# Start and end of a three-layer interaction network: load order, bank use and the place of four steps

### What is the reference?

```python
h = x                                   # (512, 32, 32)
for i, (W, b) in enumerate(zip((W0, W1, W2), (b0, b1, b2))):   # 128, 128 and 1 outputs
    z = jnp.einsum('bhd,bmd,ohm->bod', h, x, W.reshape(O, H, F))
    z = jax.nn.relu(z + b[None, :, None])
    if i < n_layers - 1:
        h, direct = (z[:, :half, :], z[:, half:, :])           # half of 128
    else:
        direct = z
    directs.append(direct)
return jnp.sum(jnp.concatenate(directs, axis=1), axis=-1)      # (512, 129)
```

### What was edited?

All early loads go through one queue, that of SyncE, weights of layer 0 first, and the first chunk's load is cut in two; the first chunk's products are made and contracted tile by tile, straight from the loaded fields. Layer 0 of chunk 1 goes into `spare`, not `acc0`, and so is contracted without waiting for chunk 0 to be taken out of `acc0`. Chunks 0 and 1 split fewer tiles. The low parts of the weights are made by GpSimd, not VectorE. ScalarE takes out layer 1 of chunk 0 earlier (before granule 1 of chunk 1, not after granule 3). Layer 1 of the last chunk goes into `acc0`, and waits for that bank and not for `acc1`; at the end VectorE takes out the last direct rows and sums them in two parts.

```diff
 RING = 5
 SPLIT = (3, 2, 3, 2, 3)
+OPENING_SPLIT = ((0, 0, 0, 2, 2), (3, 2, 2, 2, 3))
 MOST = max(SPLIT)
 LAYER1 = ((0, 0), (1, 0), (0, 1), (1, 1))
 LEAVE1_AFTER = RING - 2
 U_AFTER = 3
+def split(i, j):
+    return OPENING_SPLIT[i][j] if i < len(OPENING_SPLIT) else SPLIT[j]
 def granule(i, j):
...
     def number(i, j):
         return granule(i, j) - (i == last)
+    def splits_to(i, j):
+        return sum(split(a, b) > 0 for a in range(i + 1) for b in range(a == last, GRANULES) if a < i or b <= j)
     with ExitStack() as ctx:
         def sb(name, shape, dt=F32):
...
                 cols = slice(p * BLOCKS * FIELDS, (p + 1) * BLOCKS * FIELDS)
                 sp.dma_start(xt[:, p % 2, :], x_cols[:, cols]).then_inc(xt_loaded[p % 2], 16)
-            load_near(0)
+            def load_w1(half):
+                some = slice(half * T1 // 2, (half + 1) * T1 // 2)
+                sp.dma_start(w1s[:, some, :], w1[:, some, :]).then_inc(w1_loaded[half], 16)
+            sp.dma_start(w0a[:, :, :], w0_straight).then_inc(w0_loaded, 16)
+            sp.dma_start(w0b[:, :, :], w0_mirrored).then_inc(w0_loaded, 16)
+            sp.dma_start(xn[:, 0, 0:NEAR + 1, :].rearrange("p t c -> p (t c)"),
+                         x_near[0:P, 0:(NEAR + 1) * CHUNK]).then_inc(opening_loaded, 16)
+            sp.dma_start(xn[:, 0, NEAR + 1:, :].rearrange("p t c -> p (t c)"),
+                         x_near[0:P, (NEAR + 1) * CHUNK:]).then_inc(xn_loaded[0], 16)
+            sp.dma_start(b0s[:, :], b0).then_inc(b0_loaded, 16)
             load_near(1)
+            load_w1(0)
+            load_w1(1)
             load_far(0)
             sp.dma_start(b1s[:, :], b1).then_inc(small_loaded, 16)
             sp.dma_start(w2s[:, :], w2).then_inc(small_loaded, 16)
...
         @block.tensor
         def _(pe):
...
-            def layer0(n, split):
-                mm = contract(n, acc0, tiles(w0a, 0), tiles(w0_hi, 0), tiles(w0_lo, 0), split, (True, False))
-                return mm
-            def layer1(n, j, split):
+            def layer0(i, acc):
+                contract(i, 0, acc, tiles(w0a, 0), tiles(w0_hi, 0), tiles(w0_lo, 0), (True, False))
+            def layer1(i, j, acc):
                 first = (j - 1) * GROUP
-                contract(n, acc1, tiles(w1s, first), tiles(w1_hi, first), tiles(w1_lo, first), split,
+                contract(i, j, acc, tiles(w1s, first), tiles(w1_hi, first), tiles(w1_lo, first),
                          (j == 1, j == GRANULES - 1)).then_inc(granule_done, 1)
+            def whole_stack(acc):
+                pe.matmul(acc[:, :], w0a[0:FIELDS, GROUP, :], first_stack[:, :], start=False,
+                          stop=True).then_inc(granule_done, 1)
...
             pe.wait_ge(w0_summed, 1)
-            layer0(0, 0)
+            for t in range(GROUP):
+                if t < GROUP - 1:
+                    pe.wait_ge(opening_ready, t + 1)
+                else:
+                    pe.wait_ge(prod_ready, 1)
+                pe.matmul(acc0[:, :], w0a[:, t, :], prod[:, 0, t, :], start=t == 0, stop=False)
             pe.wait_ge(stack_prod_ready, 1)
-            pe.matmul(acc0[:, :], w0a[0:FIELDS, GROUP, :], first_stack[:, :], start=False, stop=True).then_inc(granule_done, 1)
+            whole_stack(acc0)
             for i in range(chunks):
-                if i < last:
-                    pe.wait_ge(h1_ready, 6 * (i + 1))
-                    pe.wait_ge(direct0_ready, i + 1)
-                    if i == 0:
-                        pe.wait_ge(w_hi_ready, 1)
+                if i == 0:
+                    layer0(0, spare)
+                    pe.wait_ge(stack_prod_ready, 2)
+                    whole_stack(spare)
+                elif i < last:
+                    left = i + 1 if i > 1 else 1
+                    pe.wait_ge(h1_ready, 6 * left)
+                    pe.wait_ge(direct0_ready, left)
+                    if i == 1:
                         pe.wait_ge(w_lo_ready, 2)
-                    layer0(number(i, 0), SPLIT[0])
-                    pe.wait_ge(stack_lo_ready, i + 1)
+                    layer0(i, acc0)
+                    pe.wait_ge(stack_lo_ready, i)
                     pe.matmul(acc0[:, :], w0_hi[0:3 * FIELDS, GROUP, :], stack[:, :], start=False,
                               stop=True).then_inc(granule_done, 1)
-                if i:
+                if i == last:
+                    pe.wait_ge(h1_ready, 6 * chunks)
+                    pe.wait_ge(direct0_ready, chunks)
+                elif i:
                     pe.wait_ge(h2_ready, i)
                     pe.wait_ge(direct1_ready, i)
                 for j in range(1, GRANULES):
                     if i == 0 and j in (1, 3):
-                        pe.wait_ge(w_hi_ready, 2 + j // 2)
-                        pe.wait_ge(w_lo_ready, 3 + j // 2)
-                    layer1(number(i, j), j, SPLIT[j])
+                        pe.wait_ge(w1_loaded[j // 2], 16)
+                    if i == 0 and j == 3:
+                        pe.wait_ge(w_lo_ready, 4)
+                    layer1(i, j, acc0 if i == last else acc1)
...
                     if i == last and j == 2:
                         pe.wait_ge(final_loaded, 32)
-                        turn(0, pairs, acc0)
+                        turn(0, pairs)
             pe.wait_ge(v_ready, pairs - 1)
             layer2(pairs - 1)
             pe.wait_ge(z2_ready, 1)
             pe.matmul(fields4[:, 0:4], z2[:, :], pick_bs[:, :], start=True, stop=True).then_inc(z2_final, 1)
-            turn(1, pairs + 1, h1[0][:, 0, :])
+            turn(1, pairs + 2)
         @block.vector
         def _(dve):
...
             def layer0(n, i):
                 dve.wait_ge(xn_loaded[i % XN_RING], near_loads(i))
-                dve.wait_ge(fields4_ready, i + 1)
+                dve.wait_ge(fields4_ready, i)
                 multiply(n, xn[:, i % XN_RING, NEAR:, :], fields4[:, :])
+            def opening():
+                dve.wait_ge(opening_loaded, 16)
+                for t in range(GROUP):
+                    if t == 1:
+                        dve.wait_ge(xn_loaded[0], 16)
+                    dve.tensor_tensor(prod[:, 0, t, :], xn[:, 0, NEAR + t, :], xn[:, 0, X4, :],
+                                      ALU.mult).then_inc(opening_ready if t < GROUP - 1 else prod_ready, 1)
...
-            def w1_lo_half(half):
-                some = slice(half * T1 // 2, (half + 1) * T1 // 2)
-                dve.wait_ge(w_hi_ready, 2 + half)
-                dve.tensor_tensor(w1_lo[:, some, :], w1s[:, some, :], w1_hi[:, some, :].bitcast(F32),
-                                  ALU.subtract).then_inc(w_lo_ready, 1)
             dve.wait_ge(w0_loaded, 32)
             dve.tensor_tensor(w0a[:, :, :], w0a[:, :, :], w0b[:, :, :], ALU.add).then_inc(w0_summed, 1)
-            layer0(0, 0)
-            dve.tensor_tensor(first_stack[:, :], xn[0:FIELDS, 0, STACK, :], fields4[0:FIELDS, :],
+            opening()
+            dve.tensor_tensor(first_stack[:, :], xn[0:FIELDS, 0, STACK, :], xn[0:FIELDS, 0, X4, :],
                               ALU.mult).then_inc(stack_prod_ready, 1)
+            mid = slice(FIELDS, 2 * FIELDS)
             dve.wait_ge(w_hi_ready, 1)
-            dve.tensor_tensor(w0_lo[:, :, :], w0a[:, 0:GROUP, :], w0_hi[:, 0:GROUP, :].bitcast(F32),
-                              ALU.subtract).then_inc(w_lo_ready, 1)
-            mid = slice(FIELDS, 2 * FIELDS)
             dve.tensor_tensor(w0_hi[mid, GROUP, :], w0a[mid, GROUP, :], w0_hi[mid, GROUP, :].bitcast(F32),
                               ALU.subtract).then_inc(w_lo_ready, 1)
             for i in range(chunks):
                 if i < last:
                     layer0(number(i, 0), i + 1)
+                if i == 0:
+                    dve.wait_ge(granule_done, 1)
+                    dve.tensor_tensor(first_stack[:, :], xn[0:FIELDS, 1, STACK, :], fields4[0:FIELDS, :],
+                                      ALU.mult).then_inc(stack_prod_ready, 1)
+                elif i < last:
+                    if i == 1:
+                        dve.wait_ge(h1_ready, 6 * 2)
+                        dve.wait_ge(direct0_ready, 2)
                     rows = slice(0, 3 * FIELDS)
                     dve.tensor_tensor(spare[rows, :], xn[rows, (i + 1) % XN_RING, STACK, :], fields4[rows, :],
                                       ALU.mult).then_inc(stack_prod_ready, 1)
-                if i == 0:
-                    w1_lo_half(0)
                 for j in range(1, GRANULES):
                     which, far = LAYER1[j - 1]
                     dve.wait_ge(h1_ready, 6 * i + (6 if which else 2))
...
-                    if i == 0 and j == 1:
-                        w1_lo_half(1)
...
+            dve.wait_ge(direct1_ready, chunks - 1)
+            sum_direct(pairs, slice(HALF, P), slice(0, 1))
+            dve.wait_ge(granule_done, number(last, 4) + 1)
+            dve.tensor_scalar(direct[HALF:P, CHUNK:PAIR], acc0[HALF:P, :], b1s[HALF:P, :], 0.0,
```

(125 more changed lines are left out.)

2 lines of the change are left out of this document (1 added, 1 removed).

### What did one profiled run look like?

How to read it: one execution, slowest core, us unless ns; L and a number is a source line. 1 busy time by engine, 2 the same in 40 slices (tenths; PEclk the granted TensorE clock), 3 DMA queues, 4 the chain that set the end, 5 groups by cost and what they waited for, 6 DMA issues and landing times.

```text
span 552.9 us, 5170 instructions
## 1 busy us (share of the span) xinstructions
PE 515.4 (93%) x1864; PEld 343.5 (62%) x1864; DVE 439.0 (79%) x278; ACT 435.5 (79%) x517; POOL 481.3 (87%) x163
## 2 busy tenths in 40 slices
PE   0568899999999999999999999999999999999985
PEld 0145566666666666676666766666666667666653
DVE  0498779888888888888888988888888988888731
ACT  1368888888888888888889888888888788888831
POOL 0079989999999999999999999999999999999970
PEclk9979799999999999999999999999999999999997
DMA  8824355434444555444445554443455544432000
GB/s 331 312 92 151 137 190 201 178 137 184 142 148 183 199 191 190 146 166 138 155 186 191 199 184 148 172 155 132 180 200 190 200 155 150 161 116 87 0 1 19
DMA packets 13130, 88.39 MB, mean 160 GB/s; under 512 B 2096, under 2 KB 4272, under 8 KB 4912
## 3 DMA queue, kind: packets, MB, share of 16 engines
q1 hardware_dynamic: 12384, 86.35, 43.0%
q10 hardware_dynamic: 720, 1.70, 0.9%
HBM read 87.79 MB, written 0.26 MB: 159 GB/s over the span
## 4 chain that ended last, share of the span: by engine, by line
PE 89%; DVE 3%; ACT 3%; DMA 2%; issue 2%; ACTq 0%; DVEq 0%
PE acc L196 35%; PE acc L205 17%; PE acc L202 17%; PE acc L201 17%; PE spare L225 2%; DVE prod L282 2%; DMA w0b<-in_w_mirrored 2%; PE acc L253 1%; ACT h L393 1%; ACT hi L377 1%; ACT h L389 0%; DVE sums L297 0%; ACT h L406 0%; DVE w_lo L313 0%; PE acc L241 0%
## 5 line engine op out<-in xcount | busy, mean ns | idle before, releaser
L369 POOL TENSOR_TENSOR lo<-prod,hi 128x1536 fp32r<-128x1536 f32 (+1 forms) x159 | 481.1, 3062 | 54.6 <-ACT hi L377 53.8
L377 ACT ACTIVATE hi<-prod 128x1536 fp32r<-128x1536 f32 (+1 forms) x159 | 208.7, 1312 | 69.7 <-DVE prod L282 66.9
L201 PE MATMUL acc<-hi,w_hi 128*128 128x512 f32 x413 | 227.7, 551 | 0.0
L196 PE MATMUL acc<-prod,w1s 128*128 128x512 f32 x384 | 188.5, 600 | 6.2 <-ACT h L406 6.2
L202 PE MATMUL acc<-hi,w_lo 128*128 128x512 f32 x413 | 163.4, 396 | 0.0
L282 DVE TENSOR_TENSOR prod<-xn,h 128x2048 f32<-128x2048 f32 x64 | 146.4, 2288 | 14.3 <-PE acc L205 8.6
L282 DVE TENSOR_TENSOR prod<-xf,h 128x2048 f32<-128x2048 f32 x64 | 145.2, 2282 | 3.9 <-PE acc L205 2.9
L205 PE MATMUL acc<-lo,w_hi 128*128 128x512 f32 x413 | 122.3, 396 | 0.0
L202 PEld LDWEIGHTS acc<-hi,w_lo 128*128 128x128 f32 x413 | 78.4, 190 | 49.8 <-issue 38.6
L201 PEld LDWEIGHTS acc<-hi,w_hi 128*128 128x128 f32 x413 | 78.4, 190 | 49.8 <-issue 32.6
L196 PEld LDWEIGHTS acc<-prod,w1s 128*128 128x128 f32 x384 | 71.5, 191 | 48.3 <-issue 31.5
(11 more groups left out here) (33 smaller groups left out, 140.2 us busy)
## 6 DMA issues: line engine op xcount, KB each, us to landing
xn<-in_x_near SPq DMA_DIRECT2D x32, 1536.0 KB, 6.3
xf<-in_x_far SPq DMA_DIRECT2D x32, 1024.0 KB, 5.2
xt<-in_x_cols SPq DMA_DIRECT2D x16, 128.0 KB, 4.9
w1s<-in_w ACTq DMA_DIRECT2D x2, 512.0 KB, 15.5
w0a<-in_w_straight ACTq DMA_DIRECT2D x1, 320.0 KB, 7.7
w0b<-in_w_mirrored ACTq DMA_DIRECT2D x1, 320.0 KB, 11.8
out<-res SPq DMA_DIRECT2D x1, 258.0 KB, 2.7
idents<-in_ident SPq DMA_DIRECT2D x1, 64.0 KB, 16.7
```

The lines of the kernel that those rows point to most:

```text
L196: mm = pe.matmul(acc[:, :], w[t], prod[:, place, t, :], start=closes[0] and t == split, stop=closes[1] and not split and t == GROUP - 1)
L201: pe.matmul(acc[:, :], w_hi[t], hi[:, place, t, :], start=False, stop=False)
L369: pool.tensor_tensor(lo[:, n % RING, some, :], prod[:, n % RING, some, :], hi[:, n % RING, some, :].bitcast(F32), ALU.subtract).then_inc(l ...
L377: act.activation(hi[:, n % RING, some, :], prod[:, n % RING, some, :], ACT.Copy).then_inc(hi_ready, 1)
```

### How long did it take before?

| what | value |
| --- | --- |
| median of 3 runs | 554.17 us |
| the profiled execution, its time / its span | 554.71 us / 552.9 us |
| TensorE matmul busy (PE) | 515.4 us (93%) |
| GpSimd busy (POOL) | 481.3 us (87%) |
| VectorE busy (DVE) | 439.0 us (79%) |
| ScalarE busy (ACT) | 435.5 us (79%) |
| DMA, mean rate | 159 GB/s |

### What did the forecast say?

TensorE was taken to set the steady pace, so only the two ends could gain: 8.5 + 7 + 2.6 - 1.5 + 1.8, about 18 us, turning 554 into 536 us, range 531 to 543.

### Did it help?

Faster: a run takes 2.9% less time than it did.

The changed kernel takes 537.16 us (median of 4 runs, 536.36 to 539.03) where the kernel before takes 553.61 us (4 runs): a ratio of 0.9712, 95% interval 0.9686 to 0.9739. It is 16.4 us faster. The profiled execution took 536.36 us, its span is 534.3 us.

A forecast was written before the change was run, and what follows sets the result against it.

The forecast's parts named there:

- The start: Before the first matmul: weights and fields first in one queue bring it from 16.13 to 7 to 8 us, 8.5 us won.
- Layer 0 of chunk 1 in the idle bank: Between layer 0 of chunks 0 and 1: contracted while ScalarE makes hidden rows, winning 7 of TensorE's 8.68 us idle.
- The earlier take-out of chunk 0's layer 1: Before chunk 1's layer 1: removes TensorE's 4.63 us wait, less 2 us possibly taken back; 2.6 us won.
- a wait at chunk 2's layer 0: TensorE may wait there, as that layer hangs on a longer ScalarE queue; may take back 2 us.
- Ten more unsplit tiles: Ten more tiles in full precision on TensorE, 0.94 us for each such tile, lose 1 to 2 us.
- The end: At the kernel's end: the 1.53 us wait goes and a shorter tail gives some tenths; 1.8 us won.
- The way to the other side: TensorE's slow passes last through chunks 0 and 1, some 33 us of work nearly doubles: 563 us; slower given 0.03.

### Why was the prediction right in size and wrong about the bank?

The main cause of the 16.4 us is an earlier start of the chain that runs through VectorE and ScalarE in the first two chunks, and fewer instructions in it; TensorE follows that chain until about 60 us. The largest single part is the order of the loads: with the weights put back on a second queue beside 12 KB rows of the first chunk, they landed at 12.96 us instead of 4.6, and the kernel took 544.4 us against 538.6 for the changed kernel in the same set of runs.

Point by point, with 538.6 us as the changed kernel's time:

- **The start, put at 8.5 us: right in kind, about 1 us too large.** It was to come from the weights landing first. In the traces the first matmul moves from 16.13 to 8.25 us and ScalarE's first take-out from 23.62 to 14.86, 8.8 us. It has two parts: the load order, 5.8 us by the run just told, and the products made tile by tile, 1.6 to 1.9 us by the marks of that run (first matmul at 14.53 us with the weights landing as late as before), not by a run of their own. The prediction let 640 KB of weights and 768 KB of fields land by 4.3 us, at the 331 GB/s of the first 12 us; the queue had moved 1.41 MB only by 6 us, at 235 GB/s. From run to run the first load varies: in six other traces with the changed kernel's loads the first matmul came at 9.85 to 10.27 us, so that 8.25 was the exception.
- **Layer 0 of chunk 1 in the idle bank, put at 7 us: this step failed.** The idle time ahead of it did shrink from 8.68 to 1.57 us, which is what the prediction read off. But with that layer put back into its old bank the kernel took 539.1 us, against 538.6: the bank by itself is worth nothing that can be told. The traces show two reasons. With the old bank TensorE waits 4.92 us and not 8.68, because ScalarE takes chunk 0 out in 4.7 us instead of 8.5: the weights' high parts and a split no longer stand in between. So 3.8 us of the gap went by the order of ScalarE's queue (no run undid that by itself). And the borrowed bank brings a wait of its own: VectorE stands still 5.15 us until ScalarE has emptied it, and behind that TensorE waits 3.71 us one layer later; both are gone with the old bank, but VectorE then stands still at other places, 5.6 us in all, and chunk 3 is reached at 60.94 instead of 61.39 us. The idle time of an engine was counted as time won, though other engines set the pace. No run kept the bank without VectorE's wait.
- **What stood in its place: VectorE and ScalarE.** With the low parts of the weights put back on VectorE (2.34 us of layer 1's between two products) the kernel took 541.2 us, 2.6 us more. The prediction had the move to GpSimd nowhere in its sum.
- **The earlier take-out of chunk 0's layer 1, put at 2.6 us: right in size, 2.6 us** (541.3 us with the take-outs of chunks 0 to 2 back in their old place). The reason given for the rest was wrong. The prediction took 2 us off for a wait at chunk 2's layer 0 behind a longer queue of ScalarE; what is left stands ahead of chunk 1's layer 1, 3.28 or 3.71 us by the trace, and ScalarE's queue was not too long: it stood idle for 5.04 us behind a sum that VectorE makes two products later. Taking that wait away won nothing either (538.7 us); TensorE began the layer without a wait and stood still 2.15 us ahead of chunk 3's layer 0 instead.
- **Ten more unsplit tiles, put at a loss of 1 to 2 us: not seen.** The prediction gave the price of an unsplit tile, 0.94 us, and none of a split one. With seven of the ten split again the time was 538.4 us, the same. TensorE's shorter work is met by a wait of 3.19 us for GpSimd, which must make the low parts of the weights first; the two cannot be told apart here.
- **The end, put at 1.8 us: right, 2.3 us by the marks** (lead at the last chunk's layer 0 16.25 us, at the end 18.6). The wait of 1.53 us is gone, and the store is issued some 0.5 us sooner after the last granule. No run tested this alone.
- **The way to the other side, slow passes through chunks 0 and 1: a part of it is there.** Eight passes take 5.5 to 6.2 us at the start and 3.70 us in the next layer, so the slow stretch ended with the first layer and not after two chunks. But it came back behind waits. After 3.28 us of standing still four passes took 1.95 us at a granted clock of 1.00; after 3.71 us, in another run of the same kernel, they took 3.75 us at a clock of 0.52 in that stretch, about the lower of the two levels, 1.2 GHz. From the end of chunk 2's layer 0 to that of chunk 3's it then took 22.3 us instead of 19.9. This goes with the spread of the changed kernel: its three runs with a mean granted clock of 0.997 took 536.4 to 537.6 us, its two at 0.990 and 0.992 took 539.5 and 539.3. The Trainium skill (TensorE: Matmul & The Clock Gate, Part 1) says that the clock is at the lower level after the engine has idled and that the point at which it rises varies from run to run; the two traces agree, with 0.52 behind the wait of 3.71 us and with 5.46 and 6.18 us for the eight first passes.

The sum: 5.8 (load order), about 1.8 (tile-wise start), 2.6 (low parts off VectorE), 2.6 (earlier take-out), 0.4 (bank) and 2.3 us (end) make 15.5 us; in the same runs as the 538.6 us the whole change is 554.15 less 538.64, 15.5 us. That they fit so well is luck: each part is uncertain by about 1 us, and taken by its ratio to the kernel before on the same chip the four measured parts (loads, low parts, take-out, bank) are 6.0, 3.6, 3.3 and 0.6 us and the sum 17.6; by the end of chunk 3's layer 0 in the traces they are 4.3, 2.0, 2.6 and -0.4 us. Parts that share one wait do not simply add either, as the bank shows. That the prediction's 18 us came out near is partly luck too: of the 6.6 us too much that it gave to the bank, the low parts that it left out made up 2.6 and the loss by unsplit tiles that did not show 1.5.

### What carries over to other kernels?

Idle time of the busiest engine is worth only what the engines that it waits for save: before a gap is booked as gain, ask whether the same producer also sets the next gap, and follow its queue through the whole opening. A borrowed buffer has to be emptied too, and another engine may be the one that then waits for it. In the opening of this kernel the engines that prepare the operands set the pace, though the matrix engine was 93% busy over the whole run. A small load that everything waits for was best at the head of the only queue; beside another queue's rows, smaller rows there let it through sooner.

### What did the runs show of the hardware that was not expected?

The row size of one queue's load set when the other queue's load was through. The second part of the layer-0 weights (2.5 KB per row) was under way for 11.8 us beside rows of 12 KB on the other queue, landed at 8.85 instead of 12.96 us when the first of these loads had rows of 6 KB, in the same order of issue on each queue, and took 3.4 us when it stood ahead of them in the one queue. By 9 us the two queues had moved nearly as many packets each, 198 and 187 beside the 12 KB rows and 333 and 311 beside the 6 KB rows, but 2.24 against 0.44 MB and 2.13 against 0.66 MB. The Trainium skill (DMA: Bandwidth & Descriptors, Queues, rings and completion order) says that each DMA engine takes turns between queues packet by packet; these counts agree with that.

The same kernel ran its passes at either clock behind nearly the same wait of TensorE (3.28 and 3.71 us), at a cost of about 2 us in 537. In a variant in which ScalarE no longer waited for VectorE's sum, a wait of 2.15 us was followed by slow passes as well, at a granted clock of 0.50 from 54.40 to 57.50 us; so the length of the last wait alone did not decide it.
